# Products with unread results on TensorE in the mean-score chain and the threshold search

## The diff under test

A helper `fill` issues f16 products of 128 columns of `places` (a constant tile of 0, 1, 2, ...) with 512 columns of it, into PSUM bank 5. Nothing reads them. Twelve are issued ahead of each of the three waits of `mean_scores`, two at the end of each round of `select`.

```diff
+FILL_CHAIN = 12
+FILL_BIT = 2
...
+            def fill(count):
+
+                for _ in range(count):
+                    pe.matmul(ps[:, 5, :], places[:, 0:128], places[:, 0:BANK], start=True, stop=True)
+
             def mean_scores(li, rest):
...
                 pe.wait_ge(work_free, work.at)
                 next(rest)
                 next(rest)
+                fill(FILL_CHAIN)
                 await_feed()
...
                 full(by_columns(bank()[:, 0:1], psa_w[:, li, 1, :], psa_b[:, li, 2:3]))
                 next(rest)
+                fill(FILL_CHAIN)
                 await_feed()
...
                 full(pe.transpose(bank()[0:2, 0:128], bounds[:, 6:8], ident[:]))
                 next(rest)
+                fill(FILL_CHAIN)
                 await_feed()
...
                     count_all(i)
                     for _ in range(left * (i + 1) // len(BITS) - left * i // len(BITS)):
                         next(rest, None)
+                    fill(FILL_BIT)
```

## The program it belongs to

```python
def psa(f, qw, qb, kw, kb, vw, vb, ow, ob):
    B, N, C = f.shape
    d = C // NUM_HEADS
    k = int(N * SPARSE_RATIO)          # SPARSE_RATIO = 0.6
    Q = (f @ qw + qb).reshape(B, N, NUM_HEADS, d).transpose(0, 2, 1, 3)
    K = (f @ kw + kb).reshape(B, N, NUM_HEADS, d).transpose(0, 2, 1, 3)
    V = (f @ vw + vb).reshape(B, N, NUM_HEADS, d).transpose(0, 2, 1, 3)
    scores = jnp.einsum('bhnd,bhmd->bhnm', Q, K) / jnp.sqrt(jnp.float32(d))
    _, idx = jax.lax.top_k(scores.mean(axis=2), k)
    sV = jnp.take_along_axis(V, idx[..., None], axis=2)
    ss = jnp.take_along_axis(scores, idx[:, :, None, :], axis=3)
    aw = jax.nn.softmax(ss, axis=-1)
    o = jnp.einsum('bhnk,bhkd->bhnd', aw, sV)
    return o.transpose(0, 2, 1, 3).reshape(B, N, C) @ ow + ob
```

## Baseline

| what | value |
|---|---|
| median of 3 runs | 2667.12 us (2604.77 to 2757.89) |
| the profiled execution's own time | 2607.41 us |
| span of its slowest core, core 2 | 2605.6 us |
| spans of the 8 cores | 2590.7 to 2605.6 us |
| mean granted TensorE clock, core 2 | 0.864 |
| PE busy / PEld busy | 2274.7 us (87%) / 1091.5 us (42%) |
| DVE busy / ACT busy / POOL busy | 1799.5 us (69%) / 1234.3 us (47%) / 318.4 us (12%) |
| L768 projections, 128x256 f32, 1152 of them | 164.8 us busy |

### One profiled run, no edit

How to read it: one execution, slowest core, us unless ns; L and a number is a source line. 1 busy time by engine, 2 the same in 40 slices (tenths; PEclk the granted TensorE clock), 3 DMA queues, 4 the chain that set the end, 5 groups by cost and what they waited for, 6 DMA issues and landing times. The chain is left out here.

```text
span 2605.6 us, 73329 instructions; the slowest of 8 cores (2590.7 to 2605.6 us)
## 1 busy us (share of the span) xinstructions
PE 2274.7 (87%) x31862; PEld 1091.5 (42%) x31862; DVE 1799.5 (69%) x3754; ACT 1234.3 (47%) x1726; POOL 318.4 (12%) x335
## 2 busy tenths in 40 slices
PE   1898789999989887999999897789999978679799
PEld 0533334444444342444444433334444433223588
DVE  6467878888824687888885266878888833655753
ACT  0144356766753452666667244346666650112122
POOL 1242100000013310000000142100000000025000
PEclk9566889999975587999999556889999998699899
DMA  2000000000000000000000000000000021100232
GB/s 79 1 2 1 13 18 11 14 12 11 7 2 2 1 11 12 15 12 13 12 12 2 1 2 1 14 14 14 15 12 12 7 49 44 26 2 2 61 92 66
DMA packets 51235, 45.33 MB, mean 17 GB/s; under 512 B 19703, under 2 KB 45562, under 8 KB 50362
## 3 DMA queue, kind: packets, MB, share of 16 engines
q1 hardware_dynamic: 48898, 39.01, 5.7%
q10 hardware_dynamic: 2016, 1.64, 0.2%
HBM read 26.06 MB, written 0.29 MB: 10 GB/s over the span
## 5 line engine op out<-in xcount | busy, mean ns | idle before, releaser
L672 ACT ACTIVATE step_room<-ps,factors 128x768 f32<-128x768 f32 (+2 forms) x876 | 768.1, 881 | 481.4 <-PE ps L973 471.6
L1479 DVE TENSOR_REDUCE max_parts<-ps 128x1 f32<-128x512 f32 (+3 forms) x1488 | 849.8, 607 | 168.0 <-PE ps L933 135.1
L990 PE MATMUL ps<-step_room,V 128*32 128x384 f32 (+4 forms) x3504 | 704.8, 480 | 25.9 <-ACT step_room L672 16.6
L994 PE MATMUL ps<-step_room,ones 128*32 128x384 f32 (+4 forms) x3504 | 715.9, 481 | 0.0
L933 PE MATMUL ps<-K,kv_big 96*32 96x512 f16 (+2 forms) x5760 | 558.0, 369 | 52.7 <-DVE max_parts L1479 23.2
L973 PE MATMUL ps<-kv_big,K 98*32 98x384 f16 (+2 forms) x6936 | 454.3, 323 | 11.2 <-DMA kv_big<-shift 11.2
L933 PEld LDWEIGHTS ps<-K,kv_big 96*32 96x32 f16 x5760 | 157.6, 94 | 391.8 <-DVE max_parts L1479 302.5
L973 PEld LDWEIGHTS ps<-kv_big,K 98*32 98x32 f16 x6936 | 204.4, 97 | 213.9 <-issue 101.4
L990 PEld LDWEIGHTS ps<-step_room,V 128*32 128x32 f32 (+3 forms) x3504 | 186.1, 110 | 148.5 <-ACT step_room L672 84.6
L1468 DVE TENSOR_SCALAR step_room<-places,place 72x128 f16<-72x128 f16 (+12 forms) x624 | 201.8, 380 | 25.6 <-PE ps L909 23.4
L576 POOL TENSOR_TENSOR O<-O,sums 128x384 f32<-128x384 f32 (+2 forms) x54 | 48.6, 899 | 1314.4 <-DVE sums L1510 1314.4
(11 more groups left out here) (283 smaller groups left out, 2427.7 us busy)
## 6 DMA issues: line engine op xcount, KB each, us to landing
kv_big<-q_high SPq DMA_DIRECT2D x288, 24.0 KB, 1.8
filt<-in_phi SPq DMA_DIRECT2D x64, 108.0 KB, 2.8
m_in<-in_m_plus SPq DMA_DIRECT2D x16, 256.0 KB, 3.4
m_in<-in_m_minus SPq DMA_DIRECT2D x16, 256.0 KB, 3.7
kv_big<-q_low SPq DMA_DIRECT2D x144, 24.0 KB, 1.8
x<-in_x SPq DMA_DIRECT2D x2, 1152.0 KB, 9.8
up_w<-in_up SPq DMA_DIRECT2D x1, 2304.0 KB
kv_big<-q_high SPq DMA_DIRECT2D x96, 18.0 KB, 1.8
```

Source lines behind the costliest of these rows:

```text
L672: act.activation(probs[0:rows, slot, :, 0:s.QC], ps[0:rows, 2 * slot:2 * slot + 2, 0:s.QC], ACT.Exp, scale=factors[0:rows, 2:3]).then_inc( ...
L990: pe.matmul(ps[DH * j:DH * (j + 1), 4 + pair, 0:s.QC], V[s.index][0:rows, b, kt, hd * DH:(hd + 1) * DH], probs[0:rows, slot, j, 0:s.QC], s ...
L994: mm = pe.matmul(ps[64 + DH * j:64 + DH * (j + 1), 4 + pair, 0:s.QC], ones[0:rows, 0:DH], probs[0:rows, slot, j, 0:s.QC], start=kt == 0, s ...
L1479: free(dve.tensor_reduce(max_parts[0:s.P, place_, hd * s.QT + qt, k:k + 1], bank()[0:s.P, 0:size], AX, ALU.max))
```

## A guess before measuring

TensorE at half clock was taken to bound the threshold search. Search (25 less 5) and gather (5) gains a layer, with the mean-score chain even, gave 75 us over three layers, cut to 55 of 2605: 2550 us, range 2480 to 2675.

## Measured

Run time went up by 1.3%.

| | before | with the change |
|---|---|---|
| median of 4 runs | 2635.94 us (2600.66 to 2757.89) | 2630.43 us (2627.27 to 2652.64) |
| ratio of the undisturbed runs | 1 | 1.0128, 95% interval 1.0085 to 1.0171 |
| profiled execution / its slowest core's span | 2607.41 / 2605.6 us | 2627.27 / 2625.5 us |
| spans of the 8 cores | 2590.7 to 2605.6 us | 2598.6 to 2625.5 us |
| mean granted clock of the slowest core (core 2 in both) | 0.864 | 0.897 |

The kernel became 1.3% slower, although its clock rose. (Two of the four runs of before, 2667.12 and 2757.89 us, were disturbed by a lower clock on some cores, as were some runs of the kernels further down; the ratios leave such runs out, the medians do not.)

A forecast was written before the change was run, and what follows sets the result against it.

The forecast's parts named there:

- TensorE bounds the search, at half clock: Each layer's threshold search: TensorE is the limit, busy throughout at clock 0.50, one round taking 3.21 us.
- the prediction's other branch: Threshold search: clock stays at 0.50, each full round grows about 1 us; slower by over 2% given chance 0.27.
- The added products lift the clock: Threshold search: if the fills raise the clock, projections take about half as long and fills use TensorE's idle time.
- The sum: Whole kernel: search and gather gains give 75 us over three layers, cut to 55 because the clock will hardly hold throughout.
- A round at full clock takes 2.4 us: Threshold search: a round falls to VectorE's chain, 0.61 plus 1.26 us plus waits, saving 0.8 us in 31 rounds.
- the 20 us a layer that the forecast took for the search: Threshold search: 25 us a layer gained, less about 5 for rounds that were never so full.
- The mean-score chain breaks even: Mean-score chain: 9 us of fills are offset by faster small products.
- The gather gains 5 us a layer: Gather of each layer: perhaps 5 us gained.
- The strongest way to the other side: Clock stays at 0.50: search loses 20 us a layer, chain 10, 2695 us; slower by over 2% given chance 0.27.

## Review

### Why the prediction was wrong

The prediction was 2550 us, 2% faster, from a base of 2605; the kernel became 1.3% slower (2627.27 us in the profiled execution against 2607.41). **The main cause:** in the threshold search the added products are paid from the first round and earn only once the clock has risen, and the clock rises late, at another round on each core. A round with one projection item went from 3.21 to 4.18 us while the clock was at 0.50 and to 2.76 us once it was at 1.00. On average 9.2 of 31 rounds of a layer ran at half clock and lost 7.9 us, 19.3 at full clock gained 7.1 us, and the slowest of eight cores, which is the time, took 330.0 us for its three searches against 314.2 before: 15.8 of the 20 us. The second cause is the chain of small products that computes the mean scores, where the 36 added products a layer cost 10 us over three layers as the median of the cores, and 4 us on the slowest core, and prepared nothing. With the chain's products alone the kernel was 0.55% slower, with the search's alone 0.50%.

The steps, one by one:

- **TensorE bounds the search, at half clock: right.** VectorE waited for the counts, and the price of the products in a slow round came out as the prediction's other branch, a clock that never rises, had it: about 1 us forecast, 0.97 measured.
- **The added products lift the clock: right, and mis-timed. This step failed.** The sum gave the search's rounds the full clock nearly from the start, with 20 us taken off for all that the clock might miss. In the trace every search began at 0.50, and stayed there for its first 3 to its first 17 rounds. The clock had fallen before the search: the chain's added products raised it, and it was at 0.50 again when the mean scores were read, in every layer and on every core. Products right ahead of the search do not cure this by themselves, since TensorE sits idle just ahead of the first round, for 4.08 us before and with the change, while VectorE prepares the first candidate; the prediction's account has no such stretch. With the chain's products left out and a burst of 12 ahead of the first count, the clock was up at 0.92 behind the burst and down at 0.50 behind the idle stretch, then of 3.14 us, and the kernel was 0.74% slower than before. With 14 more products in the idle stretch 22 of 24 searches began at full clock and none at half, the way from the mean scores to the threshold went from 325.8 to 294.4 us, and the kernel was 0.98% faster than before. The Trainium skill, page "TensorE: Matmul & The Clock Gate", section "What's actually happening", says that the throttled state is the default and that activity releases it; the burst agrees, with 0.50 over its first 3.6 us and 0.92 behind. The Trainium skill, "TensorE: Matmul & The Clock Gate", section "HAM oscillation — how this bites in real kernels", says that a long enough wait between two groups of products puts the array back to half clock, so that the next group starts slow; the clock of 0.92, then 0.65, then 0.50 around the idle 3.14 us agrees.
- **A round at full clock takes 2.4 us: too small, 2.76.** VectorE's instruction that forms the next candidate, at 0.18 us in the round that the estimate was taken from, took 1.01 us when a GpSimd subtraction ran beside it, and with the change GpSimd ran beside it in 627 of 720 rounds (177 before). The count did not get faster either: its group took 0.69 us at both clocks. The gain of a round was thus 0.45 us and not 0.8, and the 20 us a layer that the forecast took for the search (25 less 5) were out of reach: even with the idle stretch filled and the clock up from the first round, the rounds of a layer shrank from 96.1 to 85.8 us, by 10.
- **The mean-score chain breaks even: wrong, +10 us (median of the cores).** At full clock a burst of 12 takes 2.76 us, and at the first place 3.31 us, as the clock rises in it. All three stand ahead of products that VectorE waits for, as the timeline of TensorE and one wait of VectorE of the kernel with the change show (start us, busy us, idle time before in brackets):

```profile
777.32 3.31 PE L791 MATMUL ps<-places 128*128 128x512 f16 x12
...
782.61 2.76 PE L791 MATMUL ps<-places 128*128 128x512 f16 x12
...
787.52 2.76 PE L791 MATMUL ps<-places 128*128 128x512 f16 x12
```

```profile
780.88 0.17 DVE L1363 TENSOR_TENSOR totals<-ps,totals 128x6 f32<-128x6 f32 x1 [6.81 <-PE ps L770]
```

  They do earn something: with 8.8 us of products the stretch behind them, up to the mean scores, took 15.7 us in place of 20.2 in that layer. But during the 104 small f32 products of that stretch the clock falls (0.66 over the stretch), and what was bought is less than what was paid.
- **The gather gains 5 us a layer: wrong.** It went from 246.9 to 245.7 us for all three, and its clock, 0.83 to 0.87 by core and layer, was the same before and with the change.
- **The strongest way to the other side** was a clock that stays at 0.50, at 2695 us. The measured case lies between the branches, and the forecast had no case for a clock that rises on each core at its own time. With the search's added products reading 2 rows in place of 128, that branch became real for the search: no rise, and 66 us more from the mean scores to the threshold, where the forecast had 60.

### What to carry to other kernels

Products that only keep the clock up are paid at half speed until it rises and earn afterwards, so ask where it will rise: find the last idle stretch of TensorE ahead of the work that is to be sped up, and do not leave it empty. Here 14 products in it cost no time and, behind a burst of 12, were worth 31 us; the burst with the stretch left empty was a loss. Size the gain by the chain that takes over once TensorE is fast, in the rows of the other engines. And where the metric is the slowest of eight cores, a change whose gain differs from core to core is worth what the worst core gets: here the cores' searches lay 4 us apart before and 25 us after.

### What the runs showed of the hardware

- Products of 512 columns over 128 rows lifted the mean clock of the 24 searches from 0.56 to 0.77 (0.78 without the chain's products); the same products over 2 rows took the same 1.03 us a pair at half clock and left it at 0.51. TensorE was busy in both, and only the rows at work in its array differed.
- The same program finds the rise in a different round on each core and in each layer: the first full round is number 4 to 18 with the change and 3 to 18 with the search's products alone, where two searches stay at 0.81 once they have risen. The Trainium skill, "TensorE: Matmul & The Clock Gate", section "What's actually happening", says that the monitor's window runs free of the kernel's start, so that the point of the rise varies from run to run. The spread fits that, but no run here moved the phase on purpose, and it stays argued. What stands in a round plays a part as well, it seems: in 13 of the 24 searches with the change the rise falls into one of the three rounds that hold two projection items (numbers 5, 9 and 14).
- Around an idle stretch of 3.14 us on TensorE, after a burst that raised the clock, the clock fell to 0.50 in all 24 searches, at the latest 1.8 us behind the stretch; with the stretch filled to 0.1 us it first fell 54 us later or more.
- The counts, 18 products of 24 columns or fewer with weights of 128x128, showed 0.69 us at 0.50 and at 1.00. A clock twice as fast does nothing for such a group in these records.
- VectorE's `cand`, the next candidate, 24 columns, took 0.18 us alone (543 of 543 before) and up to 1.02 us with a subtraction of GpSimd beside it.
